# A fused transformer block: the first norm in other beats, group 0's keys and queries first, and another bank for the last y

## What was changed

The squares of groups 4 to 7 (`a_mean`) move from beat 8g-28 to 8g-30, the inverse root stays in beat 8g-28 and the scaling moves to 8g-26, and GpSimd's order within a beat is new. Ahead of the beats, keys and queries of group 0 are projected before group 1 is transposed, and the orders of ScalarE and VectorE follow; group 0's values come after the sixth `raw`, and the zeros of the second `va` buffer are written by ScalarE instead of VectorE. The y of the last window is accumulated in the first half of `score` instead of `proj`, and waits for the last exponential instead of for the window before to be read.

```diff
@@ -61,7 +61,7 @@
     SCALE = float(DH) ** -0.5
     assert D == 128 and L == 128 and W == 512 and B % (2 * NB) == 0 and H * DH == D and HC == 4
 
-    MEAN, XT1, HI1 = -28, -23, -15
+    MEAN, INV1, SCALE1, XT1, HI1 = -30, -28, -26, -23, -15
     VALUE, KEY, QUERY = -7, -14, -13
     STACK = -12
     RAW, MAXT = -7, -3
@@ -232,6 +232,9 @@
 
         def ffn_dst(n):
             return ffn[:] if n < SPREAD else (raw[:, 0:512], raw[:, 512:1024], ffn[:])[(n - SPREAD) % 3]
+
+        def out_dst(g, w):
+            return score[:, 0:512] if g == G - 1 and w == WIN - 1 else proj[:]
 
         def scores_in(T):
             return T if 0 <= T < BEATS * G else None
@@ -475,13 +478,15 @@
 
                     pe.wait_ge(s_qrest, min(g + 4 + w, G))
                     pe.wait_ge(s_va, min(g + 3 + w, G))
-                    if g + w > 0:
+                    if g == G - 1 and w == WIN - 1:
+                        pe.wait_ge(s_exp, BEATS * G)
+                    elif g + w > 0:
                         pe.wait_ge(s_fin, WIN * g + w)
                 pe.wait_ge(s_h, PIECES * g + HC * w + 2 * half + 2)
                 for ch in (2 * half, 2 * half + 1):
                     for b in range(PB):
 
-                        mm = pe.matmul(proj[:, b * D:(b + 1) * D], hT[:, HC * w + ch, b * L:(b + 1) * L],
+                        mm = pe.matmul(out_dst(g, w)[:, b * D:(b + 1) * D], hT[:, HC * w + ch, b * L:(b + 1) * L],
                                        ffn_out_s[:, ch, :], start=(ch == 0 and b == 0), stop=(ch == HC - 1),
                                        skip_group_check=True)
                 mm.then_inc(s_y, 1)
@@ -494,22 +499,22 @@
             pe.wait_ge(s_ident, 1)
             for b in range(NB):
                 a_transpose(0, b)
+            a_key(0)
+            a_query(0)
             for b in range(NB):
                 a_transpose(1, b)
-            a_key(0)
-            a_query(0)
             a_key(1)
             a_query(1)
             b_raw(0, 0)
             b_raw(0, 1)
-            a_values(0)
             b_raw(0, 2)
             b_raw(0, 3)
             b_raw(0, 4)
             b_maxT(0, 0)
+            b_raw(0, 5)
             a_transpose(2, 0)
             a_transpose(2, 1)
-            b_raw(0, 5)
+            a_values(0)
             a_transpose(2, 2)
             b_raw(0, 6)
             a_transpose(2, 3)
@@ -649,22 +654,27 @@
             act.wait_ge(s_mod, 4)
             for b in range(NB):
                 a_norm(0, b)
-            for b in range(NB):
-                a_norm(1, b)
             a_high(0, s_k, key_dst(0), kp, s_khi)
+            a_middle(0, s_krest, k_rest, kp, s_kmid)
             a_high(0, s_q, query_dst(0), qp, s_qhi)
-            a_middle(0, s_krest, k_rest, kp, s_kmid)
+            a_norm(1, 0)
+            a_norm(1, 1)
             a_middle(0, s_qrest, q_rest, qp, s_qmid)
             stack_high_queries()
+            a_norm(1, 2)
+            a_norm(1, 3)
             a_high(1, s_k, key_dst(1), kp, s_khi)
             a_high(1, s_q, query_dst(1), qp, s_qhi)
             a_middle(1, s_krest, k_rest, kp, s_kmid)
             a_middle(1, s_qrest, q_rest, qp, s_qmid)
             a_mean(2)
+            a_mean(3)
+            zero_fill(va[1][:].rearrange("l b v -> l (b v)"), s_va0[1])
+            a_norm(2, 0)
+            a_norm(2, 1)
             a_values(0)
-            a_mean(3)
-            for b in range(NB):
-                a_norm(2, b)
+            a_norm(2, 2)
+            a_norm(2, 3)
             for T in range(LAST + 1):
                 for g, _ in due(T, KEY + 1, since=2):
                     a_high(g, s_k, key_dst(g), kp, s_khi)
@@ -811,7 +821,7 @@
             def d_final(g, w):
                 dve.wait_ge(s_y, 2 * WIN * g + 2 * w + 2)
                 dve.wait_ge(s_resid, WIN * g + w + 1)
-                dve.tensor_tensor(x_s[:, window_cols(g, w)], proj[:, 0:PB * D],
+                dve.tensor_tensor(x_s[:, window_cols(g, w)], out_dst(g, w)[:, 0:PB * D],
                                   resid[:, g % 2, PB * w:PB * (w + 1), :].rearrange("l b d -> l (b d)"),
                                   ALU.add).then_inc(s_fin, 1)
 
@@ -830,18 +840,16 @@
             a_mean(1)
             dve.wait_ge(s_attnw, 16)
             dve.tensor_copy(qk_hi[:], attn_w_s[:, 0:2, :]).then_inc(s_whi, 1)
-            a_hi(0, 0)
-            lo_first(0)
+            for n in range(2):
+                a_hi(0, n)
+                lo_first(n)
             scale_first(1)
-            a_hi(0, 1)
-            lo_first(1)
+            a_rest(0, key_dst(0), kp, k_rest, s_khi, s_klo, s_krest)
+            a_rest(0, query_dst(0), qp, q_rest, s_qhi, s_qlo, s_qrest)
+            a_hi(1, 0)
+            lowest_first(q_rest, qp, s_qmid, s_qlo)
+            a_hi(1, 1)
             zero_values(0)
-            a_rest(0, key_dst(0), kp, k_rest, s_khi, s_klo, s_krest)
-            a_hi(1, 0)
-            a_hi(1, 1)
-            a_rest(0, query_dst(0), qp, q_rest, s_qhi, s_qlo, s_qrest)
-            lowest_first(q_rest, qp, s_qmid, s_qlo)
-            zero_values(1)
             a_rest(1, key_dst(1), kp, k_rest, s_khi, s_klo, s_krest)
             a_rest(1, query_dst(1), qp, q_rest, s_qhi, s_qlo, s_qrest)
             for t in range(HQ):
@@ -982,23 +990,24 @@
                 for g, i in due(T, INV2, NB, 2):
                     d_inv(g, i)
                     d_scale(g, i)
+                for g, i in due(T, HI2, NB, 2):
+                    d_lo(g, i)
+                for g, w in due(T, RESID, WIN, HC):
+                    d_resid(g, w)
                 for g, _ in due(T, KEY + 1, since=2):
                     a_lowest(g, k_rest, kp, s_kmid, s_klo)
-                for g, _ in due(T, MEAN, since=4):
-                    a_inv(g)
-                    a_scale(g)
+                for g, _ in due(T, QUERY + 1, since=2):
+                    a_lowest(g, q_rest, qp, s_qmid, s_qlo)
+                for g, _ in due(T, HI1, since=2):
+                    a_lo(g, 0)
+                    a_lo(g, 1)
                 if T == HQ + 1:
                     pool.wait_ge(s_whi, 2)
                     pool.tensor_tensor(ffn_lo[:], ffn_in_s[:], ffn_hi[:].bitcast(F32), ALU.subtract).then_inc(s_wlo, 1)
-                for g, w in due(T, RESID, WIN, HC):
-                    d_resid(g, w)
-                for g, i in due(T, HI2, NB, 2):
-                    d_lo(g, i)
-                for g, _ in due(T, HI1, since=2):
-                    a_lo(g, 0)
-                    a_lo(g, 1)
-                for g, _ in due(T, QUERY + 1, since=2):
-                    a_lowest(g, q_rest, qp, s_qmid, s_qlo)
+                for g, _ in due(T, INV1, since=4):
+                    a_inv(g)
+                for g, _ in due(T, SCALE1, since=4):
+                    a_scale(g)
 
 
 def kernel(x, cond_256, L0_cond_Wq, L0_cond_Wk, L0_cond_Wv, L0_cond_Wo, L0_cond_g1w, L0_cond_g1b, L0_cond_b1w,
```

## What the kernel has to compute

```python
def _tc_rmsnorm(x, t, gw, gb, bw, bb):
    g = (t @ gw.T + gb)[:, None, :]
    b = (t @ bw.T + bb)[:, None, :]
    inv_rms = jax.lax.rsqrt(jnp.mean(x * x, axis=-1, keepdims=True) + EPS)
    return g * x * inv_rms + b
def _attention(x, Wq, Wk, Wv, Wo):        # 16 heads of 8 features
...
    attn = jnp.einsum('blhd,bmhd->bhlm', q, k) / scale
    p = jax.nn.softmax(attn, axis=-1)
    o = jnp.einsum('bhlm,bmhd->blhd', p, v).reshape(B, L, D)
    return o @ Wo.T
def _swiglu(x, gate_w, hid_w, out_w):     # 512 hidden features
    return jax.nn.silu(x @ gate_w.T) * (x @ hid_w.T) @ out_w.T
...
x = x + _attention(_tc_rmsnorm(x, t, g1w, g1b, b1w, b1b), Wq, Wk, Wv, Wo)
x = x + _swiglu(_tc_rmsnorm(x, t, g2w, g2b, b2w, b2b), gate_w, hid_w, out_w)
return x + x_in                           # x_in is the x that came in
```

## Where the time went without the edit

| | |
|---|---|
| time, median of 3 (lowest to highest) | 260.07 us (259.96 to 260.92) |
| profiled execution: its own time, span | 261.01 us, 259.1 us |
| TensorE busy (matmuls) | 223.4 us, 86% |
| VectorE busy | 204.0 us, 79% |
| ScalarE busy | 161.9 us, 62% |
| GpSimd busy | 111.7 us, 43% |
| chain that ended last: TensorE, issue, GpSimd | 53%, 18%, 14% of the span |

### Its profile

One profiled execution on the slowest core, in us unless ns is written; L12 is line 12 of the kernel. 1 busy time (PEld: TensorE's weight loads), 2 busy tenths in 40 slices (PEclk: granted clock), 3 DMA queues, 4 the chain that ended last, 5 costly groups with the idle time before them and its releaser, 6 DMA issues.

```text
span 259.1 us, 8235 instructions
## 1 busy us (share of the span) xinstructions
PE 223.4 (86%) x3048; PEld 179.2 (69%) x3048; DVE 204.0 (79%) x491; ACT 161.9 (62%) x351; POOL 111.7 (43%) x183
## 2 busy tenths in 40 slices
PE   2437578778977999899989999999999999899894
PEld 2325355446766877687778878887888778687894
DVE  4775875868887899789978998899988998555673
ACT  5535446856785688567865776667656665665430
POOL 8344832494545254725292436234523232423320
PEclk9999858979999999999999999999999999999999
DMA  6859500530251015300350036003600000000001
GB/s 182 320 148 201 143 4 21 157 82 3 65 143 46 23 26 136 113 3 25 104 146 24 25 84 164 24 27 79 169 24 25 4 23 3 25 3 24 22 20 40
DMA packets 18818, 18.77 MB, mean 72 GB/s; under 512 B 3644, under 2 KB 17980, under 8 KB 18652
## 3 DMA queue, kind: packets, MB, share of 16 engines
q1 hardware_dynamic: 18252, 17.80, 24.6%
q10 hardware_dynamic: 528, 0.46, 0.7%
HBM read 3.22 MB, written 2.10 MB: 21 GB/s over the span
## 4 chain that ended last, share of the span: by engine, by line
PE 53%; issue 18%; POOL 14%; DVE 7%; ACT 4%; SPq 2%; DMA 2%; POOLq 0%; ACTq 0%
PE proj L484 8%; PE pv L424 8%; PE ffn L317 5%; PE score L407 4%; PE raw L380 4%; PE ffn L319 4%; PE ffn L318 4%; PE proj L346 4%; DVE nmax L746 3%; POOL inv L886 2%; PE tok L439 2%; PE tok L443 2%; SPq L251 2%; POOL qp L907 2%; POOL inv L915 2%
## 5 line engine op out<-in xcount | busy, mean ns | idle before, releaser
L746 DVE TENSOR_REDUCE nmax<-raw 128x8 f32<-128x1024 f32 x61 | 74.3, 1217 | 5.5 <-PE raw L380 5.4
L592 ACT ACTIVATE p_s<-score 128x1024 f32<-128x1024 f32 x64 | 65.4, 1022 | 16.7 <-PE score L407 15.6
L424 PE MATMUL pv<-p_s,va 128*32 128x128 f32 x1024 | 42.2, 283 | 2.5 <-ACT xn L610 1.9
L317 PE MATMUL ffn<-xn_hi,ffn_hi 128*128 128x256 f32 x106 | 34.7, 328 | 2.4 <-POOL xn_lo L928 2.3
L484 PE MATMUL proj<-ffn_out_s,hT 128*128 128x128 f32 x256 | 33.8, 275 | 0.4 <-DVE x_s L814 0.4
L621 ACT ACTIVATE th<-ffn 128x256 f32<-128x256 f32 x53 | 20.4, 384 | 20.3 <-PE ffn L319 20.3
L803 DVE SCALAR_TENSOR_TENSOR gated<-th,ffn 128x256 f32<-128x256 f32 x53 | 22.0, 416 | 13.7 <-ACT th L621 13.3
L424 PEld LDWEIGHTS pv<-p_s,va 128*32 128x32 f32 x1024 | 25.0, 110 | 10.2 <-issue 5.0
L484 PEld LDWEIGHTS proj<-ffn_out_s,hT 128*128 128x128 f32 x256 | 31.2, 191 | 0.6 <-issue 0.5
L928 POOL TENSOR_TENSOR xn_lo<-xn,xn_hi 128x128 fp32r<-128x128 f32 x32 | 14.7, 460 | 35.0 <-DVE xn_hi L794 35.0
L319 PE MATMUL ffn<-xn_hi,ffn_lo 128*128 128x256 f32 x106 | 29.7, 280 | 0.0
(11 more groups left out here) (126 smaller groups left out, 451.4 us busy)
## 6 DMA issues: line engine op xcount, KB each, us to landing
ks<-kp SPq DMA_DIRECT2D x48, 128.0 KB, 2.4
qs<-qp SPq DMA_DIRECT2D x45, 128.0 KB, 2.5
out_y<-x_s SPq DMA_DIRECT2D x16, 128.0 KB, 1.8
x_s<-in_x SPq DMA_DIRECT2D x1, 1536.0 KB, 10.4
qs<-shift SPq DMA_DIRECT2D x64, 4.0 KB
x_s<-in_x SPq DMA_DIRECT2D x2, 256.0 KB, 3.6
ffn_in_s<-in_ffn_in_w SPq DMA_DIRECT2D x1, 512.0 KB, 6.3
qs<-qp ACTq DMA_DIRECT2D x3, 128.0 KB, 3.5
```

The costliest lines, as they stand in the source:

```text
L317: pe.matmul(dst, w_hi, v_hi, start=True, stop=False)
L424: mm = pe.matmul(pv[VW * j:VW * j + VW, (t % 2) * L:(t % 2 + 1) * L], va[vbuf(g)][:, t // 2, at:at + VW], p_s[:, (BEATS * g + t) % PBUF, p ...
L592: act.activation(p_s[:, n % PBUF, :], score[:], ACT.Exp, scale=SCALE).then_inc(s_exp, 1)
L746: dve.tensor_reduce(heads[:, :, t % 2, :], raw_dst(g, t)[:].rearrange("l (e j m) -> l e j m", e=HALVES, j=HQ), AX.X, ALU.max, negate=True) ...
```

## Forecast, written ahead of the run

The prediction took TensorE to set the time in the middle of the kernel. It summed 2.4 us (later groups), 0.7 (first such norm) and 0.5 (start) to 3.6 us gained, so 256.5 us, range 254.0 to 259.3.

## Timing with the edit

New time over old: 0.9889, so faster.

The changed kernel takes 257.63 us (257.42 to 258.46, four runs) against 260.5 us (259.96 to 261.28) for the kernel before beside it: a ratio of 0.9889, 95% interval 0.9863 to 0.9914, or 2.87 us less. The forecast was 256.5 us. The two profiled spans differ by 3.5 us (259.1 and 255.6), more than the medians do: the profiled execution of before, at 261.01 us, was one of the slower ones, and of the 19 runs of before beside the first four experiments four took 263.49 us or more, so that medians and ratios there can differ by 1 us and more.

The account below looks back on a forecast made before the run.

Parts of the forecast that it names:

- this stretch: Beats before the feed-forward starts: the first norm standing there, moved like the later ones, gains 0.7 us.
- 0.8 us for each of the three later groups: Mid-kernel groups of eight beats with both norms: spreading the first norm gains 0.8 us each, 2.4 us in all.
- GpSimd reaching xn_lo: Mid-kernel: without its wait for the squares GpSimd gets there more than 0.64 us sooner, the length of TensorE's wait.
- the wait for a second norm: Mid-kernel: TensorE's 0.30 us wait probably stays, as the squares now delay the second norm of another even beat.
- The 3.46 us wait for the squares: Mid-kernel: GpSimd's idle time until ScalarE's four squares arrive, 3.46 us, goes with the squares two beats earlier.
- The start: Ahead of the beats: group 0's keys and queries come up to 1.2 us sooner, much is lost, 0.5 us counted.
- The reason given for losing most of it: At the start: group 1's norms follow ScalarE's transfer issues, its stacking is later, and shift rows queue behind it on SyncE.
- The last y: End of the kernel: gives nothing, since its second half needs hT, ready only at 254.98 us.
- The strongest other way: Later group 1 keys push first scores 1 to 2 us back, squares hold TensorE as before: 261.5 us; slower, chance 0.07.

Follow-up runs that it names:

- the first four experiments: Changed kernel with only group 4 spread, 258.73 us; with group 4 in its old beat, 259.73; with the old start, 258.07; kernel before with gaps filled, 260.05.

## Looking back

### Why the prediction was right, and where its sum was wrong

**The outcome.** The forecast was faster, 256.5 us in a range from 254.0 to 259.3; measured were 257.63 us against 260.5. The main cause is group 4's first norm, which stood whole in beat 4: with group 4's norm alone put back the kernel took 259.73 us, 2.1 us more, and with group 4's norm alone spread it took 258.73 us and kept the 2.1 us gain of beats 4 to 8 in its trace. The size is rough: measured against the runs of before beside each, putting it back costs 1.0 us by the ratios (0.9926 against 0.9889).

**What the gain of beats 4 to 8 is made of.** In the profiled executions, 0.70 us came in beat 4 at once, because ScalarE's squares no longer stood in that beat; with the squares early and GpSimd's work left as before the same 0.70 us came. Another 1.4 us came in beats 6 and 7. About 1.0 us of that is TensorE's clock: before, TensorE waited 1.19 us for GpSimd, and then the granted clock was 0.50 (1.2 GHz) from 56 to 58 us; with its waits in beats 4 and 6 filled by idle transposes, and nothing else changed, the clock stayed at 1.00 in the trace and 0.99 us came back. In medians that filling was worth 0.6 us (260.05 against 260.68), with an interval that nearly reaches none, so how much of it the other executions have is open. The remaining 0.4 us fits the wait for GpSimd, which fell from 1.19 to 0.68 us; no run shows that part alone. The prediction put this stretch at 0.7 us, without a sum for it: right in sign, a third of its size in the traces. It named neither the squares' share of beat 4 nor the slow products behind the wait.

**The step that failed: 0.8 us for each of the three later groups, 2.4 us in all.** It took the difference between a group with a first norm (27.40 us) and one without (26.20 us) as the price of where the norm stood, and counted on GpSimd reaching xn_lo, the low part that the feed-forward products wait for, more than 0.64 us sooner. With the change a group of eight beats with a first norm took 27.32 us, before 27.30, and one without 26.24 us. Two things failed. The first is the new beat: with the four squares in it ScalarE is busy for 3.6 us of a beat of 3.8, whichever beat has them. Moved, they lengthened beat 18 by 0.60 us, while beats 20 and 22 became shorter by only 0.43 and 0.22. Only group 5 gave something, 0.63 us; groups 6 and 7 together 0.16. The prediction had seen that the squares would hold up something in their new beat, and counted 0.30 us for it, the wait for a second norm; the beat lost 0.60. That it isn't that wait was shown by putting the squares behind the second norm: 257.79 us, no faster, and the beat still 3.80 us.

**GpSimd's order, the second thing.** The 3.46 us wait for the squares went, as forecast, but TensorE's wait for xn_lo fell only from 0.64 to 0.41 us, since the inverse root stands between the query part and the second norm now. With GpSimd's order of before and only the squares early, that wait was gone, beat 22 took 2.36 us (3.07 before, 2.85 with the change), a group with a first norm took 26.81 us, and groups 6 and 7 gained 1.15 us instead of 0.16. So of the 1.05 us between a group with a first norm and one without, about 0.5 us was the price of where the work stood, and GpSimd's new order gave that back; the other half stayed in every kernel run here. The kernel with GpSimd's old order still took 258.46 us; in its profiled execution one long GpSimd subtraction met a VectorE instruction, and 2.9 us were lost behind that. So the new order on GpSimd is not what made the gain, but it put that subtraction at a better time. A kernel with the old order and the subtraction at the later time was not run.

**The start: forecast 0.5 us, nothing shown.** With the old order ahead of the beats the changed kernel took 258.07 us (256.69 to 259.01) beside 257.63 us with the new one, too wide to tell them apart. The reason given for losing most of it was right: VectorE began the shift rows 0.52 us sooner, but they then stood behind group 1's stacking on SyncE until 30.00 us and started at 30.05 us instead of 30.22. Whether the first products run slowly weighs more there: with the same code, the same eight products took 2.07 us in one execution and 1.16 in another, whose first exponential started 1.04 us sooner.

**The last y, in a bank of its own: nothing, as forecast.** Its first half starts sooner, its second half waits for hT (0.49 us), and between the last exponential and the end of the span nothing was won: the exponential starts 3.74 us sooner, the span ends 3.5 us sooner.

**The strongest other way**, first scores 1 to 2 us later, did not come: the first exponential starts 0.15 us sooner in the trace of the change. What it said of the squares, that they would hold TensorE in their new beat as long as in the old one, nearly did: that beat lost 0.60 us, and beats 20 and 22 together won 0.65.

That the time came so near the forecast is luck: two errors nearly cancelled. In the traces the later groups gave 0.8 us instead of 2.4, beats 4 to 8 gave 2.1 instead of 0.7.

### What to carry to other kernels

The difference between a stretch with a piece of work and one without it is not the price of where the work stands: here about half of it stayed wherever the work went. Price a move by the beat that it leaves and the beat that it enters, engine by engine, and look for one that has no room. A wait on TensorE in a thinly filled stretch can cost more than its length, since the products behind it may run at half the clock: read the granted clock right behind each wait that a change takes away. Compare starts of kernels only over several executions.

### What the runs showed of the hardware

A VectorE instruction can stand until a GpSimd instruction has ended. The mean of squares, which reads x twice, took 0.29 us by itself and 2.11 us when it began 0.38 us behind a GpSimd subtraction of 2.35 us; a cast that mostly takes 0.22 us elsewhere took 1.26 us beside the same subtraction. Both ended with it, within 0.15 us. The Trainium skill's page "SBUF — State Buffer", "Who interferes with whom", says that the two engines share one port pair as an exclusive lock, which casts in a two-port mode and instructions with two SBUF inputs need; these durations agree, though no run shows which mode the cast ran in.

The granted clock is not to be relied on in the first stretch of a trace: it reads 1.00 from 20 to 26 us in the trace of before, where the eight products took 2.07 us, and 1.00 in the trace where they took 1.16 us. The durations of equal instructions tell the level there.
